# A token-mixer kernel whose four compute engines get their instructions in another order

## The chip, the cores and the metric

One core of a Trainium2 chip runs the kernel. The metric is the device time of one execution in microseconds (us): the median of several runs, and the span of one profiled execution for everything inside it. TensorE (PE), VectorE (DVE), ScalarE (ACT), GpSimd (POOL) and the DMA queue of SyncE (SP) each run their own instructions in program order, and wait for each other by semaphores.

## The reference, cut to what matters

For x of shape (4, 2048, 256) in float32, four residual layers follow each other:

```python
x = x + attn_a(layernorm(x))   # per-head decay scan over time, RMS norm, @ o_w.T
x = x + ffn(layernorm(x))      # x @ W.T plus one of four low-rank experts, picked by a router softmax
x = x + attn_b(layernorm(x))   # qkv of 16 heads x 64; softmax over the FIRST axis (4 entries); @ w_out.T; residual inside
x = x + ffn(layernorm(x))      # the same weights again
```

Softmax and attention of attn_b run over the four batch entries at one time step, so a block of 128 time steps is independent of the others but for the state of the scan in attn_a.

## The kernel before

The 2048 time steps are cut into 16 blocks of 128. A block goes through five stages, k=4 (load, first statistics) down to k=0 (second FFN, store); in slot t an engine works on block t+k-1 in stage k, so five blocks are in flight and slot t=-3 is the first, t=16 the last. Slots t=2 to 11 run in a loop of two slots, the others are written out (`run_slots`). In each engine's `slot` the order of its work is written by hand as `if on[k]:` pieces; `wait(sem, k)` waits for the block of stage k. All five stages are on from t=1 to t=12, and PE's four (k=0 to 3) from t=1 to t=13.

What the names of the steps mean, with their lines in the kernel before:

- `rest(0)` (small<-W_FFN,XT, L421): router products of the first FFN. DVE `keep_rest`, ACT `norms`, POOL `router_logits`, DVE `maximum`, POOL `router_choice` and `router_gate` follow; `gate_T(0)`, ACT `keep_gT(0)` (hgT, L707) and `up(0)` (L443) end that FFN.
- `qkv_group(par, g)` (L393, six matmuls): group g writes one of three PSUM banks, chosen by `QKV_BANK`. For half h of the heads, the ten groups are three key differences, four queries, three value differences. Queries are read by DVE `product` (QK, L1294) and `total` (SC, L1301); keys and values by ACT `keep_qkv` (L680).
- `below_maximum(h)` (SM L1308, SD L1310), ACT `softmax_exp(h)` (SE L715), `probabilities(h)` (PR L1318), POOL `pv(h,i)` (PV<-V,PR L949) and `add_last_key(h,i)` (L957), PE `o_transposes(h,i)` (L451), ACT `high_oT`, DVE `low_oT` (OT_LO L1278), PE `out_project(i)` (acc<-W_OUT, L459), DVE `add_attn_b` (L1270) with `minus_mean(3)` (NM L1214): attention b.
- `statistics(x, 2)` (BS, MV, NM L1208, VE), POOL `attn_b_scales`, ACT `attn_b_rows` (L721), PE `transposes(XN, ln_T[2])` (L402), ACT `keep_xlT`, POOL `differences` (XD L982), ACT `high_d`, POOL `low_d` (DLO L991, semaphore `dl_ready`): the operand of the key groups; `low_x` (XL L987) that of the queries.
- `scan` (Y L1225, carry L1229), ACT `squares` (YSQ L687), POOL `sum_of_squares` (L962), PE `project` (L409, L413), DVE `mean_square` (MS L1232), POOL `rms_scale` (RMS L966), DVE `add_attn_a` (L1238): attention a.

Of the kernel before, what the change touches and what calls it, by code (L numbers as in the profile page):

```python
# [37 lines left out]
def token_mixer_stack(nc, x, out, ident, same_head, log_decay, qk, norm_w, o_wT, w_qkvT, w_v, w_outT,  # L38
# [6 lines left out]
    with ctx:  # L45
# [209 lines left out]
        QKV_BANK = (0, 1, 2, 2, 1, 2, 1, 2, 0, 1, 0, 1, 0, 2, 0, 1, 1, 0, 0, 2)  # L255
# [91 lines left out]
        def _(pe):  # L347
# [130 lines left out]
            def slot(t, at, par, n):  # L478
                wait, ends = waiter(pe, t, at)
                on = stages(t)  # L480
                if on[1]:
                    wait(qkv_kept[12], 1)
                    qkv_group(par, 14)
# [3 lines left out]
                if on[1]:  # L487
                    wait(qkv_kept[9], 1)
                    qkv_group(par, 15)
                if on[3]:  # L490
# [4 lines left out]
                if on[0]:  # L495
                    wait(ffn_added[0], 2)
                    ends(acc_users, 0)
                    out_project(0)
                if on[1]:
                    qkv_group(par, 13)  # L500
# [10 lines left out]
                if on[2]:  # L511
                    wait(ln_rows[2], 2)
                    wait(scanned, 3)
                    ends(tp1_users, 2)
# [3 lines left out]
                if on[1]:  # L518
                    wait(qkv_kept[14], 1)
                    qkv_group(par, 17)  # L520
                    wait(qkv_kept[15], 1)
                    qkv_group(par, 16)
# [9 lines left out]
                if on[1]:  # L532
                    wait(qkv_kept[13], 1)
                    qkv_group(par, 19)
                    wait(qkv_kept[17], 1)
                    qkv_group(par, 18)
                if on[0]:
                    wait(ln_rows[3], 0)
                    wait(oT_kept[0], 1, 0)
                    transposes(XN3, ln_T[3])  # L540
                if on[2]:
                    wait(dl_ready, 2)
                    wait(qkv_kept[16], 1)
                    if t == -1:
                        pe.wait_ge(weights_ready, 4)
                    qkv_group((par + 1) % 2, 1)
                    wait(qkv_kept[19], 1)
                    qkv_group((par + 1) % 2, 2)
                if on[0]:
                    wait(xT_ready[1], 0)  # L550
                    wait(ms_ready, 3)
                    rest(1)
                if on[2]:
                    wait(qkv_kept[18], 1)
                    qkv_group((par + 1) % 2, 0)
                if on[1]:
                    o_transposes(0, 1)
                if on[2]:
                    wait(xl_ready, 2)
                    wait(qkv_kept[1], 2)  # L560
                    qkv_group((par + 1) % 2, 4)
                if on[1]:
                    wait(pv_added[0], 1, 2)
                    o_transposes(0, 2)
                if on[2]:
                    wait(qkv_kept[2], 2)
                    qkv_group((par + 1) % 2, 3)
                if on[0]:
                    wait(x1_ready, 3)
                    base(1)  # L570
                if on[1]:
                    wait(pv_added[0], 1, 3)
                    wait(oT_kept[0], 1, 1)
                    o_transposes(0, 3)
                if on[2]:
                    qkv_group((par + 1) % 2, 10)
                if on[0]:
# [3 lines left out]
                if on[2]:  # L581
                    wait(qkv_kept[4], 2)
                    qkv_group((par + 1) % 2, 11)
                if on[1]:
                    wait(pv_added[1], 1, 0)
                    wait(hgT_kept[1], 0)
                    ends(tp0_users, 6)
                    o_transposes(1, 0)
                if on[2]:
                    wait(qkv_kept[3], 2)  # L590
                    qkv_group((par + 1) % 2, 5)
                    wait(qkv_kept[10], 2)
                    qkv_group((par + 1) % 2, 8)
# [4 lines left out]
                if on[0]:  # L598
                    wait(hgT_kept[1], 0)
                    up(1)  # L600
                if on[2]:
                    wait(qkv_kept[11], 2)
                    qkv_group((par + 1) % 2, 6)
# [3 lines left out]
                if on[1]:  # L607
                    wait(pv_added[1], 1, 1)
                    ends(tp1_users, 7)
                    o_transposes(1, 1)  # L610
# [890 lines left out]
```

## Time and profile before

| | us |
|---|---|
| median of 3 runs | 1182.16 (1182.02 to 1182.46) |
| the profiled execution's own time | 1180.43 |
| its span, first to last instruction | 1178.6 |
| PE busy in the span | 1068.9 (91%) |
| DVE busy | 948.8 (81%) |
| POOL busy | 908.7 (77%) |
| ACT busy | 578.9 (49%) |

The profiled execution is 1.7 us below the median, and 1.83 us of its time lie outside the span. Times of rows below are us from the start of the span. In a timeline row the first number is the start, the second the length, "xN" merges N instructions, and brackets at the end hold the idle time before and what released the engine. Matmuls overlap in their records; the time a matmul takes from the next one is the distance between starts.

### The profile page before, as it was taken

To read this page: it belongs to the slowest core of one execution; us is meant where nothing else is said; L and a number is where in the kernel's file an instruction comes from. 1 tells how busy PE (TensorE), PEld (TensorE's weight loads), DVE (VectorE), ACT (ScalarE), POOL (GpSimd) and SP (SyncE) were. 2 spreads that over 40 slices of the span, in tenths; PEclk is the share of its full clock that TensorE was granted. 3 is DMA by queue.
4 is the path that set the end of the run, shared out by engine and by line. 5 is a ranking of instruction groups with operands and counts; after the bars stand their busy time and mean duration, and the time that the engine had idled before them with its cause. 6 is when DMAs were issued, how large, how long until landed. Compare 5 with 4: busy or idle time off the path is not lost.

```text
span 1178.6 us, 18938 instructions
## 1 busy us (share of the span) xinstructions
PE 1068.9 (91%) x6762; PEld 779.0 (66%) x6762; DVE 948.8 (81%) x1553; ACT 578.9 (49%) x1449; POOL 908.7 (77%) x1131
## 2 busy tenths in 40 slices
PE   2549799999999999999999999999999999999974
PEld 2435467776776767776776767776776767766663
DVE  3247899898989899898979898898979798797721
ACT  1335354636364654636364654636373755544312
POOL 1244878889788878889788878789787978788662
PEclk9769899999999999999999999999999999999986
DMA  6000000100000000100000000100000000000000
GB/s 244 1 0 19 1 18 2 36 1 19 19 18 18 18 18 0 36 0 18 18 18 18 18 18 0 36 0 18 18 18 19 18 19 2 18 1 20 1 18 18
DMA packets 20024, 23.51 MB, mean 20 GB/s; under 512 B 1693, under 2 KB 18698, under 8 KB 19850
## 3 DMA queue, kind: packets, MB, share of 16 engines
q1 hardware_dynamic: 19978, 22.91, 5.9%
q8 instruction: 27, 0.44, 0.2%
q14 instruction: 19, 0.16, 0.0%
HBM read 14.52 MB, written 8.39 MB: 19 GB/s over the span
## 4 chain that ended last, share of the span: by engine, by line
DVE 37%; PE 31%; POOL 12%; issue 12%; ACT 7%; DMA 0%; SPq 0%; DVEq 0%; POOLq 0%; ACTq 0%
PE qkv_ps L393 9%; DVE QK L1294 7%; PE acc L459 6%; DVE SC L1301 6%; DVE OT_LO L1278 4%; PE acc L413 4%; POOL PV L949 4%; DVE Y L1225 4%; DVE BS L1203 3%; PE small L421 3%; PE tp L402 3%; DVE SD L1310 3%; POOL XL L987 2%; DVE NM L1208 2%; PE tp L451 2%
## 5 line engine op out<-in xcount | busy, mean ns | idle before, releaser
L949 POOL TENSOR_TENSOR PV<-V,PR 128x1536 f32<-128x1536 f32 x128 | 352.7, 2761 | 11.8 <-DVE PR L1318 11.8
L1294 DVE TENSOR_TENSOR QK<-K,qkv_ps 128x1536 f32<-128x1536 f32 x128 | 222.4, 1748 | 4.6 <-PE qkv_ps L393 1.8
L1301 DVE TENSOR_REDUCE SC<-QK 128x24 f32<-128x1536 f32 x128 | 221.5, 1741 | 0.7
L710 ACT ACTIVATE OT_HI<-tp 128x512 f16<-128x512 f32 x128 | 75.1, 587 | 232.2 <-PE tp L451 232.2
L957 POOL TENSOR_TENSOR PV<-PV 128x512 f32<-128x512 f32 x128 | 162.8, 1273 | 5.0
L393 PE MATMUL qkv_ps<-W_HI,DHI 128*128 128x512 f16 x384 | 146.2, 381 | 1.1 <-DVE QK L1294 0.8
L393 PE MATMUL qkv_ps<-W_HI,DLO 128*128 128x512 f16 x384 | 146.1, 381 | 0.0
L393 PE MATMUL qkv_ps<-W_LO,DHI 128*128 128x512 f16 x384 | 146.1, 380 | 0.0
L459 PE MATMUL acc<-W_OUT_HI,OT_HI 128*128 128x256 f16 x512 | 140.4, 274 | 2.5 <-DVE OT_LO L1278 2.4
L451 PE MATMUL tp<-identity,PV 128*128 128x128 f32 x1024 | 135.3, 276 | 7.5 <-DVE carry L1229 3.5
L459 PE MATMUL acc<-W_OUT_LO,OT_HI 128*128 128x256 f16 x512 | 140.2, 274 | 0.0
L459 PE MATMUL acc<-W_OUT_HI,OT_LO 128*128 128x256 f16 x512 | 140.2, 274 | 0.0
L451 PEld LDWEIGHTS tp<-identity,PV 128*128 128x128 f32 x1024 | 119.9, 144 | 27.3 <-issue 10.3
L1278 DVE TENSOR_TENSOR OT_LO<-tp,OT_HI 128x512 f16<-128x512 f32 x128 | 86.1, 683 | 39.0 <-ACT OT_HI L710 39.0
L393 PE MATMUL qkv_ps<-W_HI,XH 128*128 128x512 f16 x256 | 97.4, 381 | 0.0
L393 PE MATMUL qkv_ps<-W_LO,XH 128*128 128x512 f16 x256 | 97.3, 380 | 0.0
L393 PE MATMUL qkv_ps<-W_HI,XL 128*128 128x512 f16 x256 | 97.1, 379 | 0.0
L905 POOL TENSOR_TENSOR RS<-VE,m_half 128x4 f32<-128x4 f32 x48 | 49.0, 1020 | 52.5 <-ACT VE L667 36.0
L402 PE MATMUL tp<-identity,XN 128*128 128x128 f32 x384 | 53.8, 286 | 30.0 <-ACT XN L673 16.9
L680 ACT ACTIVATE V<-qkv_ps 128x512 f32<-128x512 f32 x96 | 57.0, 594 | 44.9 <-PE qkv_ps L393 44.7
L663 ACT ACTIVATE junk_rows<-X,NM 128x256 f16<-128x256 f32 x128 | 63.2, 497 | 25.0 <-DVE NM L1214 25.0
L402 PEld LDWEIGHTS tp<-identity,XN 128*128 128x128 f32 x384 | 46.1, 148 | 40.4 <-issue 28.3
(152 smaller groups left out, 2256.6 us busy)
## 6 DMA issues: line engine op xcount, KB each, us to landing
X<-in_x SPq DMA_DIRECT2D x16, 512.0 KB, 3.9
out_x<-X SPq DMA_DIRECT2D x16, 512.0 KB, 2.9
PV<-in_w_qkvT SPq DMA_DIRECT2D x3, 1024.0 KB, 10.7
FFN<-in_w_v SPq DMA_DIRECT2D x1, 1024.0 KB, 4.8
V<-in_w_outT SPq DMA_DIRECT2D x1, 768.0 KB, 6.6
W_FFN<-in_w_ffnT SPq DMA_DIRECT2D x1, 335.0 KB, 3.5
WO_A<-in_o_wT SPq DMA_DIRECT2D x1, 256.0 KB, 2.8
V<-in_w_outT SPq DMA_DIRECT2D x1, 256.0 KB, 6.7
```

The costliest lines, as they stand in the source:

```text
L393: mm = pe.matmul(qkv_ps[QKV_BANK[g]][:, :], a[:, c, i, :], w[:, c, col:col + FH], start=n == 0, stop=n == 3 * ND - 1)
L402: mm = pe.transpose(tp[:, c, s * P:(s + 1) * P], src[:, s, c * P:(c + 1) * P], identity[:, :])
L451: mm = pe.matmul(tp[:, (S * h + i) % 2, q * P:(q + 1) * P], PV[:, i, j, q * P:(q + 1) * P], identity[:, :], is_transpose=True, start=j == ...
L459: mm = pe.matmul(acc[:, s, :], o[:, c, s * P:(s + 1) * P], w[:, c, :], start=n == 0, stop=n == 3 * NF - 1)
L663: a = act.activation(junk_rows[:, s, :], src[:, s, :], ACT.Square, bias=NM[k][:, s:s + 1], accum_out=MV[k][:, s, 1:2])
L680: act.activation(dst, qkv_ps[QKV_BANK[g]][:, :], ACT.Copy, scale=(O_SCALE if kind == "v" else 1.0 / W_SCALE) / W_SCALE).then_inc(qkv_kept[ ...
L710: act.activation(OT_HI[:, S * h:S * h + S, i * P:(i + 1) * P], tp[:, (S * h + i) % 2, :].rearrange("p (q n) -> p q n", q=NF // 2), ACT.Cop ...
L949: pool.tensor_tensor(PV[:, i, :, :].rearrange("p j (g d) -> p j g d", g=HH), V[h][:, :, :].rearrange("p j (g d) -> p j g d", g=HH), PR[h][ ...
L957: pool.tensor_tensor(PV[:, i, 1, :], PV[:, i, 1, :], PV[:, i, 2, :], ALU.add).then_inc(pv_added[h], 1)
L1278: dve.tensor_tensor(OT_LO[:, S * h:S * h + S, i * P:(i + 1) * P], tp[:, (S * h + i) % 2, :].rearrange("p (q n) -> p q n", q=NF // 2), OT_H ...
L1294: dve.tensor_tensor(QK[i % 2][:, :, :], K[h][:, :, :], qkv_ps[QKV_BANK[g]][:, None, :].broadcast_to([P, NKEY, FH]), ALU.mult).then_inc(qkv ...
L1301: summed[i % 2] = mark(dve.tensor_reduce(SC[h][:, i, 1:4, :], QK[i % 2][:, :, :].rearrange("p j (g d) -> p j g d", g=HH), AX.X, ALU.add))
```

## The change

Every step and its arithmetic stay. The order of steps in the four `slot` functions is another, and with it the waits and the PSUM bank of each group. In DVE's function the slot begins elsewhere, so that many steps carry a stage one higher and stand in a slot one lower; that alone moves nothing. SP is unchanged. The core of the diff (PE's first, then ACT's, POOL's and DVE's; further moves of groups, transposes and keeps are left out):

```diff
-        QKV_BANK = (0, 1, 2, 2, 1, 2, 1, 2, 0, 1, 0, 1, 0, 2, 0, 1, 1, 0, 0, 2)
+        QKV_BANK = (2, 1, 0, 1, 0, 0, 2, 1, 0, 2, 0, 1, 2, 1, 0, 1, 2, 1, 2, 0)
...
                 if on[2]:
                     wait(dl_ready, 2)
-                    wait(qkv_kept[16], 1)
+                    wait(qkv_kept[19], 1)
...
-                    qkv_group((par + 1) % 2, 1)
-                    wait(qkv_kept[19], 1)
-                    qkv_group((par + 1) % 2, 2)
...
+                    qkv_group((par + 1) % 2, 2)
+                if on[0]:
+                    wait(xT_ready[1], 0)
+                    rest(1)
...
                 if on[3]:
                     wait(ln_rows[1], 3)
-                    wait(oT_kept[1], 1, 0)
+                    wait(oT_kept[0], 1, 3)
                     transposes(XN, ln_T[1])
...
-                    wait(s_ready[0], 1)
-                    softmax_exp(0)
                 if on[2]:
                     wait(hgT_done[0], 2)
                     keep_gT(0)
                     if t == -1:
                         high_weights()
...
+                if on[1]:
+                    wait(s_ready[0], 1)
+                    softmax_exp(0)
+                    wait(qkv_done[12], 1)
+                    keep_qkv(12)
+                    keep_qkv(10)
                 if on[3]:
                     wait(scanned, 3)
                     squares()
                     if t == -2:
                         temperature()
-                if on[2]:
+                if on[0]:
+                    wait(oT_done[1], 0, 3)
+                    high_oT(1, 3)
+                if on[2]:
+                    wait(ln_scale[2], 2)
+                    attn_b_rows(x_of(2))
...
                 if on[1]:
                     settle()
+                    wait(pv_done[0], 1, 0)
+                    add_last_key(0, 0)
+                    settle()
+                    pv(0, 2)
+                    settle()
                     wait(pv_done[0], 1, 1)
                     add_last_key(0, 1)
+                    settle()
+                    wait(oT_done[1], 0, 3)
+                    pv(0, 3)
+                    settle()
+                    wait(pv_done[0], 1, 2)
+                    add_last_key(0, 2)
...
+                if on[3]:
+                    settle()
+                    wait(ms_ready, 3)
+                    rms_scale()
                 if on[2]:
                     settle()
                     wait(dh_ready, 2)
                     low_d(DLO[(par + 1) % 2], DHI[(par + 1) % 2])
...
+                    add_attn_b(wait, 1, R[par], n, t)
+                if on[2]:
+                    wait(qkv_done[13], 2)
+                    product(1, 0)
+                    wait(qkv_done[16], 2)
+                    product(1, 3)
+                    wait(oT_high[0], 2, 0)
+                    low_oT(0, 0)
+                    total(wait, 2, 1, 3)
+                    total(wait, 2, 1, 0)
+                if on[4]:
+                    wait(projected, 4)
+                    mean_square()
```

On POOL, in the loop, these rows stood from the second half of attention b's scales to `low_x` (PV<-V,PR is `pv`, PV<-PV is `add_last_key`, RS and NR are `row_scale(3)`):

```order
L949 TENSOR_TENSOR PV<-V,PR 128x1536
L272 ISA
L957 TENSOR_TENSOR PV<-PV 128x512
L962 TENSOR_TENSOR YSQ<-YSQ 128x512
L272 REGISTER_ALU
L957 TENSOR_TENSOR PV<-PV 128x512
L982 TENSOR_TENSOR XD<-XLT 128x768
L905 TENSOR_TENSOR RS<-VE,m_half 128x4
L906 TENSOR_TENSOR NR<-NM,RS 128x4
```

And in the kernel after the change, from the same place on:

```order
L950 TENSOR_TENSOR YSQ<-YSQ 128x512
L272 ISA
L945 TENSOR_TENSOR PV<-PV 128x512
L937 TENSOR_TENSOR PV<-V,PR 128x1536
L272 REGISTER_ALU
L945 TENSOR_TENSOR PV<-PV 128x512
L937 TENSOR_TENSOR PV<-V,PR 128x1536
L272 REGISTER_ALU
L945 TENSOR_TENSOR PV<-PV 128x512
L893 TENSOR_TENSOR RS<-VE,m_half 128x4
L894 TENSOR_TENSOR NR<-NM,RS 128x4
L970 TENSOR_TENSOR XD<-XLT 128x768
```

The fourth `pv` of the half came behind `low_d` before and now stands ahead of `differences`; right behind the second piece come RMS, then DLO, which stood in the opposite order with that `pv` between them.

On DVE, these rows stood in the loop from `add_attn_b` to `below_maximum(1)`:

```order
L1270 SCALAR_TENSOR_TENSOR X,MV<-acc,R 128x256 x4
L1214 TENSOR_SCALAR NM<-MV 128x4
L1294 TENSOR_TENSOR QK<-K,qkv_ps 128x1536
L1301 TENSOR_REDUCE SC<-QK 128x24
L1294 TENSOR_TENSOR QK<-K,qkv_ps 128x1536
L272 ISA
L1278 TENSOR_TENSOR OT_LO<-tp,OT_HI 128x4x128
L1232 TENSOR_SCALAR MS<-small 128x4
L1301 TENSOR_REDUCE SC<-QK 128x24
```

After the change the same place reads:

```order
L1257 SCALAR_TENSOR_TENSOR X,MV<-acc,R 128x256 x4
L1201 TENSOR_SCALAR NM<-MV 128x4
L1281 TENSOR_TENSOR QK<-K,qkv_ps 128x1536 x2
L272 ISA
L1265 TENSOR_TENSOR OT_LO<-tp,OT_HI 128x4x128
L1288 TENSOR_REDUCE SC<-QK 128x24 x2
L1219 TENSOR_SCALAR MS<-small 128x4
```

One more `total` (SC) now stands ahead of `mean_square` (MS).

## Rows read from the trace of the kernel before

**Rows 1.** Windows over all engines: stretch, its length, busy time by engine, clock

```profile
331.50:991.85 660.35, 645.32 (x4201) 471.69 (x4201) 589.61 (x951) 354.28 (x901) 562.38 (x701) 1.00 0.05 16
```

**Rows 2.** Timeline of PE in one slot of the loop

```profile
560.08 1.91 PE L421 MATMUL small<-W_FFN,XT 128*128 128x83 f32 x16
561.82 1.04 PE L451 MATMUL tp<-identity,PV 128*128 128x128 f32 x8
562.70 0.38 PE L393 MATMUL qkv_ps<-W_HI,DHI 128*128 128x512 f16 x1
...
563.99 1.03 PE L466 MATMUL acc<-W_VO,XLT 128*128 128x256 f32 x4
...
574.28 0.61 PE L443 MATMUL acc<-W_UP,hgT 96*128 96x256 f16 x4 [0.82 <-ACT hgT L707]
...
583.89 1.06 PE L451 MATMUL tp<-identity,PV 128*128 128x128 f32 x8 [0.30 <-DVE carry L1229]
...
587.73 0.28 PE L459 MATMUL acc<-W_OUT_HI,OT_HI 128*128 128x256 f16 x1 [0.15 <-DVE OT_LO L1278]
...
623.71 1.06 PE L402 MATMUL tp<-identity,XN 128*128 128x128 f32 x8 [0.46 <-DVE OT_LO L1278]
...
626.35 1.91 PE L421 MATMUL small<-W_FFN,XT 128*128 128x83 f32 x16
```

**Rows 3.** Timeline of DVE in the same slot

```profile
574.57 0.26 DVE L1318 TENSOR_TENSOR PR<-SE,SI 128x96 f32<-128x96 f32 x1
...
578.04 2.44 DVE L1208 TENSOR_SCALAR NM<-MV 128x4 f32<-128x4 f32 x1
...
583.65 3.42 DVE L1294 TENSOR_TENSOR QK<-K,qkv_ps 128x1536 f32<-128x1536 f32 x2
586.98 0.69 DVE L1278 TENSOR_TENSOR OT_LO<-tp,OT_HI 128x512 f16<-128x512 f32 x1
587.59 3.40 DVE L1301 TENSOR_REDUCE SC<-QK 128x24 f32<-128x1536 f32 x2
...
592.40 0.17 DVE L1214 TENSOR_SCALAR NM<-MV 128x4 f32<-128x4 f32 x1
...
599.25 0.16 DVE L1232 TENSOR_SCALAR MS<-small 128x4 f32<-128x4 f32 x1 [0.97 <-PE acc L413]
```

**Rows 4.** Timeline of POOL in the same slot

```profile
573.39 1.26 POOL L957 TENSOR_TENSOR PV<-PV 128x512 f32<-128x512 f32 x1
574.98 5.48 POOL L949 TENSOR_TENSOR PV<-V,PR 128x1536 f32<-128x1536 f32 x2 [0.32 <-DVE PR L1318]
...
588.92 1.27 POOL L962 TENSOR_TENSOR YSQ<-YSQ 128x512 f32<-128x512 f32 x1
...
597.80 1.64 POOL L991 TENSOR_TENSOR DLO<-XD,DHI 128x768 f16<-128x768 f32 x1
...
602.12 1.06 POOL L966 TENSOR_TENSOR RMS<-MS,m_half 128x4 f32<-128x4 f32 x1
```

**Rows 5.** Instructions of line L1214: count, duration ns min/median/max

```profile
L1214 DVE TENSOR_SCALAR NM<-MV x32: 169/170/2230, 34.8 to 1151.0; 128x4 f32<-128x4 f32 x32
```

**Rows 6.** Timelines of DVE, ACT and PE at the second slot

```profile
73.23 0.17 DVE L1229 COPY carry<-Y 128x8 f32<-128x8 f32 x1
72.29 2.08 ACT L721 ACTIVATE XN<-X,NR,R 128x256 f32<-128x256 f32 x4 [8.04 <-POOL NR L978]
83.70 1.32 ACT L687 ACTIVATE YSQ<-Y,c_gain 128x512 f32<-128x512 f32 x2
86.48 1.05 PE L409 MATMUL small<-ones,YSQ 128*128 128x1 f32 x8 [1.53 <-POOL YSQ L962]
92.82 0.16 DVE L1232 TENSOR_SCALAR MS<-small 128x4 f32<-128x4 f32 x1 [19.41 <-PE acc L413]
```

**Rows 7.** Timelines of PE and POOL: a later ramp slot, and the drain

```profile
130.45 1.97 PE L402 MATMUL tp<-identity,XN 128*128 128x128 f32 x8 [7.11 <-ACT XN L721]
1108.92 1.04 POOL L905 TENSOR_TENSOR RS<-VE,m_half 128x4 f32<-128x4 f32 x1 [4.24 <-ACT VE L667]
```

More of the change, by code:

```diff
@@ L487, in slot @@
                 if on[1]:
-                    wait(qkv_kept[9], 1)
+                    wait(qkv_kept[11], 1)
                     qkv_group(par, 15)
+                    qkv_group(par, 12)
+                if on[0]:
+                    wait(ffn_added[0], 2)
+                    ends(acc_users, 0)
+                    out_project(0)
                 if on[3]:
@@ L494, in slot @@
                         sim_sums()
[L495 to L498, printed above, removed]
                 if on[1]:
-                    qkv_group(par, 13)
+                    wait(qkv_kept[10], 1)
+                    qkv_group(par, 14)
                 if on[0]:
@@ L794, in slot @@
                         high_weights()
+                if on[1]:
+                    wait(s_ready[0], 1)
[3 more added lines that the diff above has]
+                    keep_qkv(10)
+                if on[3]:
+                    wait(scanned, 3)
+                    squares()
+                    if t == -2:
+                        temperature()
                 if on[0]:
@@ L799, in slot @@
                     wait(ln_scale[2], 2)
-                    wait(ln_T[0], 3)
                     attn_b_rows(x_of(2))
@@ L817, in slot @@
                     high_oT(0, 0)
-                    keep_qkv(17)
+                if on[2]:
+                    residual(x_of(2), R[(par + 1) % 2])
+                if on[0]:
+                    wait(ln_scale[3], 0)
+                    rows(X3, XN3, 3)
                 if on[2]:
@@ L1428, in slot @@
                     product(0, 0)
-                if on[4]:
-                    head_statistics(4, x_of(4), (par + 3) % 2, n)
+                    total(wait, 2, 0, 1)
+                if on[0]:
+                    wait(ffn_done[1], 0)
+                    add_ffn(X3, 1)
                 if on[1]:
+                    wait(oT_high[1], 1, 0)
+                    low_oT(1, 0)
                     wait(oT_high[0], 1, 3)
@@ new lines, in slot @@
+                if on[3]:
+                    wait(rest_done[0], 3)
+                    keep_rest(0)
+                if on[2]:
+                    total(wait, 2, 0, 2)
+                    wait(vo_done, 2)
+                    add_value_0(R[(par + 1) % 2])
+                if on[3]:
+                    wait(lg_ready[0], 3)
+                    maximum(0)
+                    wait(e_ready[0], 3)
+                    router_sum(0)
+                if on[1]:
+                    wait(oT_high[1], 1, 2)
+                    low_oT(1, 2)
@@ new lines, in slot @@
+                if on[2]:
+                    total(wait, 2, 0, 3)
+                    below_maximum(0)
+                    wait(exp_ready[0], 2)
+                    probabilities(0)
+                if on[3]:
+                    wait(ffn_done[0], 3)
+                    add_ffn(x_of(3), 0)
+                    wait(ffn_added[0], 3)
+                    statistics(x_of(3), 2)
+                    if t == -2:
+                        low_weights()
+                if on[4]:
+                    wait(ln_T[0], 4)
+                    wait(scanned, 3)
+                    scan()
+                    if t == -3:
+                        ffn_weights()
```

334 lines of the change are left out of this document (120 added, 214 removed).

## The prediction

> **What bounds the kernel now.** I read the windows first. Ten slots of the loop take 660.35 us, 66.04 each, and PE is busy for 645.32 of them [rows 1]: PE idles 1.5 us in a slot, so in the steady part the most that a perfect order can win is 1.5 us x 12 full slots = 18 us. I then read PE's timeline for what those idle stretches are. In the slot from 560.08 there are four, 0.82 (ACT's hgT), 0.30 (DVE's carry), 0.15 and 0.46 (DVE's OT_LO) [rows 2]; the last is that long in only one slot of two, which leaves the mean of 1.5. So PE is nearly full, but its waits all end on DVE or on what DVE releases. That makes the period a loop through the engines, and I split it at three rows. A: from the start of rest(0) at 560.08 to the end of PR at 574.57 + 0.26 = 574.83, 14.75 us. B: from there to out_project(3) at 587.73, 12.90. C: from there to the next rest(0) at 626.35, 38.62 [rows 2, 3]. The sum, 66.27, is this slot; with the mean of 0.23 instead of 0.46 us for its last wait it is the 66.04.
>
> The last thing to see is that some DVE instructions take far longer than they should. NM of L1208 takes 2.44 us at 578.04, on 128x4 elements, and ends at 580.48; POOL's two `pv` run from 574.98 to 580.46 [rows 3, 4]. NM of L1214 takes 0.17 at the median and 2.23 at most [rows 5]; at 592.40, with no `pv` running, 0.17 [rows 3]. The multiplies of QK that read PSUM show nothing of it. So a small DVE instruction on SBUF waits until POOL's running instruction ends. The Trainium skill (page "SBUF — State Buffer", section "Who interferes with whom") says that DVE in a 2-port mode, or with two SBUF inputs, and GpSimd hold a shared port pair for a whole instruction while the other fully blocks. By that rule, the trace agrees (2.44 against 0.17); if instead NM kept its 0.17 wherever POOL stands, the sum below would be that of the first rival.
>
> **The change part by part, in the steady slot.** (1) ACT now keeps hgT before softmax_exp(0). The 0.82 us that PE waited for hgT goes, since a whole group stands between gate_T(0) and up(0) and ACT is free. But SE, and with it PR, now comes after gate_T(0), and POOL's leg is the same as before: router, pv(1,3), add_last_key(1,3), which ended at 573.39 + 1.26 = 574.65, 14.57 after rest(0) [rows 4]. PR reads SBUF twice, so it ends no earlier than that plus 0.26. A is 14.5 to 14.9; I take 14.6, as maximum(0) comes a little earlier in DVE's new order.
>
> (2) B is the same chain in the same order: PR, add_ffn, statistics with NM blocked until the second `pv` ends, scan, two products, low_oT(1,3). 12.9. The wait that left hgT is now at out_project(3) or one step ahead of it.
>
> (3) C without waits is 38.62 - 0.62 (the gap between starts at 623.71) = 38.0. The new order has one qkv group fewer in C (562.70 to 563.99, 1.29) and one o_transposes more (561.82 to 562.70, 0.88) [rows 2]: 37.6.
>
> (4) The new wait in C is at the first key group, which waits for dl_ready. Take the start of out_project(3) as 0. NM of minus_mean(3) is asked for at 592.40 - 587.73 = 4.67, as before, since nothing ahead of it moved. POOL: the carry released PE at 583.89, 3.84 ahead of 0 [rows 2]; squares now run at once (1.32 [rows 6]), sum_of_squares from -2.4 to -1.1 (1.27), then add_last_key to 0.2 (1.27), pv to 2.9 (5.48 / 2 = 2.74), add_last_key to 4.2, pv(0,3) from 4.2 to 6.9 [rows 4]. Before the change POOL had nothing running at 4.67; now NM falls into pv(0,3) and is blocked 2.2 us. DVE goes on at 6.95: two products (583.65 to 586.98, 3.33), low_oT (0.61, 586.98 to 587.59), and two totals (3.40) where one stood before [rows 3]: MS from 14.3 to 14.45, against 599.25 - 587.73 = 11.5 before. RMS (1.06) now stands ahead of DLO (1.64) [rows 4]: dl_ready at 17.1. PE: MS waited for project, which ended near 599.2, that is 11.4 [rows 3]; out_project(3), transposes, two groups, o_transposes and project stand in C as before. Two groups, transposes (0.88, as o_transposes) and a group follow: 11.4 + 2.6 + 0.9 + 1.3 = 16.1 [rows 2]. PE waits 1.0 us. Bounds: 0 if NM is not blocked, 1.9 if another POOL instruction (up to 1.3 or 2.7) ends behind DVE's again; the value is the nearest rows' sum.
>
> (5) The wait of transposes(XN, ln_T[1]) for OT_LO stays, in one slot of two, since up(1), add_ffn and two low_oT still stand ahead of it: 0.2 mean.
>
> Steady sum: 14.6 + 12.9 + 37.6 + 1.0 + 0.2 = 66.3, against 66.04: 0.26 x 12 = 3 us slower. With its parts' bounds, 65.5 to 67, it is -6 to +11.
>
> **The ramps.** In slot t=-1 ACT now waits for scanned (73.23 + 0.17 = 73.4), squares for 1.32, and only then makes attn_b_rows, which started at 72.29 [rows 6]: 74.8, 2.5 later, and PE's value weights and transposes behind it. Squares being done, the 1.53 us wait for YSQ at 86.48 goes [rows 6]: project is 1.0 later. MS at 92.82 becomes 93.8; RMS and DLO now follow it (0.3 for the hand-overs, 1.06, 1.64): the first key group at 96.8, against 92.8 just behind project: +4.0. In slot t=0 that lateness reaches transposes at 130.45 through up(0), with a wait there of 7.11 us already [rows 7]. From there PE has no stage-0 work and gains part of it back. I take +3 at the start of the steady part (bounds 0, if that slack absorbs it, and 5). In the drain POOL idles 4.24 us at 1108.92 for VE [rows 7] with pv(0,3) behind it; pv now runs inside that. Most of it was hidden: I take -2 (bounds 0 and -4.2). Edits at nothing: the loads wait for R as before and residual stands earlier on ACT; a load has most of a slot to land; the QKV banks change with the groups, and the kept groups precede the new ones by over 2 us in my layout.
>
> **Sum.** 3 + 3 - 2 = 4 us slower. Against the profiled execution's own 1180.43 that is 1184.4; the median is 1.73 above that execution, which gives 1186. What a measurement of this kernel can tell from no change is about 0.2%, 2.4 us: 1179.8 to 1184.5.
>
> **The rivals.** (a) Faster: NM slips through. The overlap is 4.2 to 4.67, half a microsecond; if POOL is 0.5 later, NM waits only for the end of add_last_key, MS comes at 12.2, dl_ready at 14.9, ahead of PE's 16.1. The period is 65.3, -0.74 x 12 = -9, with the ramps -8: 1174. For it: the margin is small. Against it: POOL and DVE both follow the same carry, so they shift together. (b) Faster still: DVE's order leaves PE no wait: 1.5 x 12 = 18 less, ramps even: 1165. Against it: A and B alone hold the period, unless PR is no longer behind POOL's leg. (c) The change does nothing measurable: ramps recover and the period stays 66.0 to 66.1: 1182. For it: gains and losses here are each under 1 us a slot. (d) Much slower: gate_T(1) waits too. In my layout hg_ready(1) comes within 0.1 us of gate_T(1), as pv(1,0), add_last_key and the router all follow low_x; each 0.5 us there costs 6 us, and 1 us gives 1198. It decides from 0.4 us per slot on.
>
> **How the numbers follow.** The forecast (1184.6 to 1191) 0.38; (c) 0.22; (a) 0.22; (b) 0.08; (d) 0.10. Faster is (a) and (b), 0.30; same 0.22; slower the forecast and (d), 0.48. For 8 in 10 the range goes from 1171, a little past (a), to 1195, halfway into (d).
>
> **What would show each step.** In PE's timeline: no wait of up(0) for hgT; a wait near 1 us for DLO ahead of the first key group (4); waits of 0.2 to 1 us for carry or OT_LO around out_project (2). In DVE's: NM behind add_attn_b over 2 us instead of 0.17. On ACT: YSQ ahead of the XN of L721, and in slot t=-1 XN 2.5 us later. A window over ten slots of 663 us. It is wrong if that NM takes 0.2, if DLO is ready ahead of PE, or if the first key group starts before 95 us.

## The result, and the profile after

The change makes the kernel slower: 1200.2 us median of 4 runs (1199.5 to 1203.3) against 1182.17 (4 runs), a ratio of 1.0157 with a 95% interval of 1.0139 to 1.0175. Forecast were 1186 and a range up to 1195: the direction was right, the size wrong by 14 us. The profiled execution took 1203.27, its span is 1201.2 us against 1178.6, so its rows have 22.6 us to explain.

I cut both spans at the start of `project` in slots t=1 and t=13. Up to the first cut: 203.2 after, 199.2 before, +3.9. The 12 slots between: 803.7 and 792.5, +11.3. From there to the end: 194.3 and 186.9, +7.4. Forecast were +3, +3 and -2.

Windows of the kernel after over ten slots, as in [rows 1] (stretch, length, busy time by engine, clock):

```profile
334.75:1006.91 672.16, 650.75 (x4203) 468.92 (x4202) 576.40 (x951) 356.58 (x902) 563.19 (x701) 0.99 0.05 17
```

The stretch is 67.2 us a slot, where the prediction wanted 66.3. PE's busy time is up by only 5.4 us where the stretch is up by 11.8. In PE's timeline `project` follows `project` by 65.3 or 66.1 us in most slots, but by 69.6, 70.2, 69.4 and 69.9 in four, t=3, 5, 7 and 9: those at whose end the loop of two slots jumps back. There, in PE's timeline (first `gate_T(0)`, the last step of a slot, then the next slot's first groups):

```profile
377.01 0.38 PE L427 MATMUL tp<-identity,hg 128*96 128x128 f16 x4
380.26 0.39 PE L393 MATMUL qkv_ps<-W_HI,DHI 128*128 128x512 f16 x1 [2.87 <-issue]
...
383.45 0.39 PE L393 MATMUL qkv_ps<-W_HI,XL 128*128 128x512 f16 x1 [0.84 <-issue]
...
515.84 0.61 PE L393 MATMUL qkv_ps<-W_HI,DHI 128*128 128x512 f16 x1 [2.83 <-issue]
```

"issue" means that PE waited for nothing that the profile shows. DVE then waits for PE (its timeline):

```profile
382.21 1.23 DVE L1249 SCALAR_TENSOR_TENSOR X<-acc,X 128x1024 f32<-128x1024 f32 x1 [2.90 <-PE acc L443]
...
389.31 3.08 DVE L1212 TENSOR_TENSOR_SCAN Y<-decay,carry,tp 128x128 f32<-128x128 f32 x8 [3.34 <-PE tp L402]
```

The list of DMA queues (packets, MB, share) has one line that changed, first the kernel before, then after:

```profile
q8 instruction: 27, 0.44, 0.2%
```

```profile
q8 instruction: 63, 1.03, 0.4%
```

36 packets more of 16 KB each, 9 for each of the loop's 4 jumps back: PE fetches its loop again. That is an inference here; the next section tests it.

Between the jumps the forecast can be read against one slot. PE:

```profile
435.45 1.91 PE L421 MATMUL small<-W_FFN,XT 128*128 128x83 f32 x16
...
458.80 1.06 PE L451 MATMUL tp<-identity,PV 128*128 128x128 f32 x8 [0.28 <-DVE carry L1216]
...
462.64 0.28 PE L459 MATMUL acc<-W_OUT_HI,OT_HI 128*128 128x256 f16 x1 [0.15 <-DVE OT_LO L1265]
...
479.50 0.39 PE L393 MATMUL qkv_ps<-W_HI,DHI 128*128 128x512 f16 x1 [0.63 <-POOL DLO L979]
```

DVE, and POOL from pv(0,3) on:

```profile
448.37 1.37 DVE L1305 TENSOR_TENSOR PR<-SE,SI 128x96 f32<-128x96 f32 x1
...
452.76 2.63 DVE L1195 TENSOR_SCALAR NM<-MV 128x4 f32<-128x4 f32 x1
...
467.31 2.06 DVE L1201 TENSOR_SCALAR NM<-MV 128x4 f32<-128x4 f32 x1
...
476.53 0.15 DVE L1219 TENSOR_SCALAR MS<-small 128x4 f32<-128x4 f32 x1
```

```profile
466.58 2.76 POOL L937 TENSOR_TENSOR PV<-V,PR 128x1536 f32<-128x1536 f32 x1
...
476.82 1.01 POOL L954 TENSOR_TENSOR RMS<-MS,m_half 128x4 f32<-128x4 f32 x1 [1.79 <-DVE MS L1219]
477.80 1.65 POOL L979 TENSOR_TENSOR DLO<-XD,DHI 128x768 f16<-128x768 f32 x1
```

In this slot, t=4, A, from rest(0) to the end of PR, is 14.29 (forecast 14.6, not under 14.5); B, to out_project(3), 12.90 (12.9); C, to the next rest(0) at 501.76, 39.12 (38.8 with its waits). The sum is 66.31 (66.3). In the slots t=6, 8, 10 and 11 PR ends at 13.17 and the slot takes 65.3: what makes the two kinds is taken up under "The statistics' NM". `minus_mean(3)`'s NM takes 2.06 where it took 0.17 [rows 3], held by `pv(0,3)`. The wait at up(0) [rows 2] is gone.

### The profile page after: what moved, and what is told of

Its sections match the earlier page's. It is cut to its first block, busy times and chain, and to the rows that moved or that the text cites. A ratio compares the mean times of both kernels' runs of the same rounds, so it can differ in the third digit from the quotient of the medians.

```text
span 1201.2 us, 18890 instructions
## 1 busy us (share of the span) xinstructions
PE 1078.1 (90%) x6762; PEld 775.8 (65%) x6762; DVE 938.3 (78%) x1553; ACT 581.8 (48%) x1449; POOL 909.9 (76%) x1131
## 4 chain that ended last, share of the span: by engine, by line
PE 47%; DVE 29%; issue 10%; POOL 9%; ACT 4%; DMA 0%; SPq 0%; POOLq 0%; DVEq 0%; ACTq 0%
PE qkv_ps L393 19%; DVE SC L1288 7%; DVE QK L1281 6%; PE acc L436 6%; PE tp L451 5%; PE acc L459 5%; DVE Y L1212 4%; PE small L421 4%; PE tp L402 3%; DVE X L1257 2%; POOL PV L937 2%; DVE OT_LO L1265 1%; DVE PR L1305 1%; PE acc L466 1%; POOL DLO L979 1%
## 5 line engine op out<-in xcount | busy, mean ns | idle before, releaser
L1281 DVE TENSOR_TENSOR QK<-K,qkv_ps 128x1536 f32<-128x1536 f32 x128 | 219.5, 1745 | 6.1 <-PE qkv_ps L393 5.5
L393 PE MATMUL qkv_ps<-W_HI,DHI 128*128 128x512 f16 x384 | 148.7, 387 | 23.2 <-POOL DLO L979 11.6
L1265 DVE TENSOR_TENSOR OT_LO<-tp,OT_HI 128x512 f16<-128x512 f32 x128 | 86.2, 684 | 16.8 <-ACT OT_HI L699 14.9
L669 ACT ACTIVATE K<-qkv_ps 128x512 f32<-128x512 f32 x96 | 54.8, 591 | 86.2 <-PE qkv_ps L393 86.1
L393 PEld LDWEIGHTS qkv_ps<-W_HI,DHI 128*128 128x128 f16 x384 | 38.0, 99 | 66.5 <-POOL DLO L979 18.7
```

What stands on the lines that cost most here:

```text
L393: mm = pe.matmul(qkv_ps[QKV_BANK[g]][:, :], a[:, c, i, :], w[:, c, col:col + FH], start=n == 0, stop=n == 3 * ND - 1)
L1265: dve.tensor_tensor(OT_LO[:, S * h:S * h + S, i * P:(i + 1) * P], tp[:, (S * h + i) % 2, :].rearrange("p (q n) -> p q n", q=NF // 2), OT_H ...
L1281: dve.tensor_tensor(QK[i % 2][:, :, :], K[h][:, :, :], qkv_ps[QKV_BANK[g]][:, None, :].broadcast_to([P, NKEY, FH]), ALU.mult).then_inc(qkv ...
```

## The experiments

The runs are named e1 to e17; what was expected of each stands in a block ahead of its result. All ratios are against runs of the kernel before on the same chip.

**Is it code loading?** A wait that is long satisfied moves the loop in PE's program and changes nothing else.

```diff
                 pe.wait_ge(head_loaded, 16 * N_LOADS[0])
+                for _ in range(80):
+                    pe.wait_ge(head_loaded, 16 * N_LOADS[0])
```

> The kernel after the change, with 80 waits that are long satisfied put on PE ahead of the loop, where PE idles for the first loads; the compiler folds them to 40 instructions. They move the loop by 40 instructions in PE's program and change nothing else. Theory (code loading): the stops of about 4.3 us at the loop's back edge come from PE fetching its own loop again, because the loop's 1714 instructions span one block of 256 more than before; moved by 40 they span as many as in the kernel before. Expected: 27 or 28 packets on the instruction queue in place of 63, no stop at the back edge, 1183 us (1180 to 1186). Rival (order): the stop is a wait of the new order that the records do not show; then moving the loop changes nothing: 1200 us, 63 packets.

e1: 1188.39 us (1185.1 to 1192.6), ratio 1.0048 (1.0031 to 1.0066), above the 1180 to 1186 expected. The instruction queue shows 27 packets again, no gap by "issue" is left in the loop, no slot exceeds 66.3. The rival is out: PE did fetch its loop again, and where the loop stands decided it. 12 us of the 18 go, and the time lies in the range forecast for the change.

> The kernel before the change, with 160 satisfied waits (80 instructions) put on PE ahead of its loop. Theory (code loading): moved by 80 the old loop too spans a block more, and fetches itself again at each of the 4 back edges: 63 packets, about 4.3 us at each, 1199 us (1194 to 1203). Rival (order): the old order has no such stop wherever it lies: 1182 us, 28 packets.

e2: 1195.12 us, 1.0123 (1.0099 to 1.0148). The old kernel too can be made to fetch again, but the time is right for another reason than the theory's: 36 packets instead of 63, one reload in the profiled execution, with a gap of 3.90 us; that slot took 70.2 instead of 66.1. The other 8.2 us of the 12.4 between this span and that of the kernel before lie ahead of t=1: the 160 waits themselves, for `project` starts first at 33.9 us instead of 26.1. The other executions took 1194.3 to 1200.2 us and leave room for more reloads, but only this one, of 1192.8, was profiled.

> Control: the kernel before the change, with 80 satisfied waits (40 instructions) ahead of its loop. Moved by 40 the old loop still spans the old number of blocks. Theory (code loading): 1182 us and 28 packets; if the waits themselves cost something, as a rival to both e1 and e2 has it, this run shows it, at 1183 to 1186.

e3: 1185.39 us, 1.0025 (1.0015 to 1.0034), 27 packets. The waits cost something: `project` starts first at 29.5 us instead of 26.1. So e1 holds 3 us that are not the change's.

**Undoing the new wait.** POOL's pv(0,3) goes back behind low_d (on e1):

```diff
-                    settle()
-                    wait(oT_done[1], 0, 3)
-                    pv(0, 3)
...
                     low_d(DLO[(par + 1) % 2], DHI[(par + 1) % 2])
+                if on[1]:
+                    settle()
+                    wait(oT_done[1], 0, 3)
+                    pv(0, 3)
```

> As e1, and POOL's pv(0,3) goes back behind low_d, where the kernel before had it. Theory (the new wait of the prediction's step 4): with no pv running when DVE comes to minus_mean(3), that instruction takes 0.17 us instead of 2.06, mean_square comes about 2 us earlier, low_d is no longer behind pv, and PE's wait of 0.63 us for DLO at the first key group goes: 0.6 us a slot over 12 slots, 7 us under e1. Rival: pv(0,3) now delays low_x and the second half's pv by 2.7 us, and the time comes back there: as e1 or up to 8 us over it.

e4: 1203.24 us, 1.0176 (1.0153 to 1.0199): 15 over e1, twice what the rival allowed. The wait for DLO is gone and that NM is short (0.58, not the 0.17 expected), but PE now waits at gate_T(1) for hg, whose router stands behind the late pv. Two other NM of the slot got longer, from 0.75 to 2.57 and from 1.09 to 2.59. DVE and PE of e4:

```profile
471.88 0.58 DVE L1204 TENSOR_SCALAR NM<-MV 128x4 f32<-128x4 f32 x1
```

```profile
498.73 0.42 PE L429 MATMUL tp<-identity,hg 128*96 128x128 f16 x4 [1.85 <-POOL hg L934]
```

Slots took 66.4 to 67.2. Given the rest of the new order, the early pv(0,3) is a gain although it makes NM wait: the new wait is real, and this move does not undo it for less than it costs.

**The waits out of the way, and a deeper shift.** The waits now stand in slot t=-1, ahead of `wait(ln_rows[2], 2)`, where PE idles for 15 us and more.

> As e1, but the 80 satisfied waits stand in slot t=-1, where PE idles 17 us for ACT's XN, instead of ahead of the first matmul. Theory: in e3 the waits themselves cost 3.3 us (the first project came at 29.5 us in place of 26.1) and here they are hidden; no stops at the back edges, 27 packets: e1 less 3.3 us, 1185 us (1183 to 1187). Rival: e3's 3.2 us come from the loop's place in the program, not from the waits at its head: then 1188 us as e1.

e5: 1189.26 us (1188.0 to 1190.8), 1.0064 (1.0051 to 1.0077). In the profile the theory holds (`project` first at 26.0, span 1186.9 against e1's 1190.5), in the medians the rival does. e1's runs differ among themselves by 7.5 us, more than the 3.3 in question; I leave it open. What e5 gives is the clean profile of the new order without reloads: 202.9 up to t=1, 789.3 for the 12 slots, 194.7 to the end.

> The kernel before the change with 240 satisfied waits (120 instructions) in slot t=-1, where PE idles 15 us. Theory (code loading by blocks of 256 instructions of 64 bytes): e2, moved by 80, ended only a few instructions behind a block's start and fetched itself again at one back edge of the profiled run; moved by 120 the loop's end lies some 50 to 80 instructions inside that block, and it fetches itself again at every back edge, like the kernel after: 63 packets, 4 stops of about 4.2 us, 1199 us (1196 to 1202). Rival: the stops in e2 were chance and belong to no place: 27 to 36 packets and 1183 to 1190 us.

e6: 63 packets and four gaps, as forecast, in the old kernel; but 1186.76 us, 1.005 (1.0038 to 1.0062), where 1199 was expected. PE at the first jump back of e6, and the windows of 7 us over its gap and behind it:

```profile
377.66 0.39 PE L393 MATMUL qkv_ps<-W_HI,XH 128*128 128x512 f16 x1 [2.18 <-issue]
```

```profile
372.00:379.00 7.00, 4.82 (x27) 3.49 (x26) 5.55 (x8) 1.22 (x3) 6.43 (x9) 1.00 0.02 5
379.00:386.00 7.00, 7.00 (x54) 5.24 (x53) 6.30 (x18) 0.00 (x0) 6.43 (x7) 1.00 0.01 2
```

The slot takes 66.9 instead of 66.1. That a reload happens at every jump of this execution is settled; what it costs is another question, and e16 takes it up:

> The kernel after with 320 satisfied waits (160 instructions) in slot t=-1, which puts its loop as far behind a block's start as that of e6: it fetches itself again at each back edge, 63 packets, with one stop of 2.2 us. Question: why a back edge costs the kernel after 4.1 us and e6 only 0.75. Theory A (order): the old order has 1.5 us of waits per slot that take up a stop, the new one has 0.6, and its back edge lies where DVE waits for up(0); so here a stop of 2.2 costs some 1.6 to 2.2 us: 4 times that over e5, 1196 us. Theory B (place): the second stop of 0.84 and the length of the first decide, and here too an edge costs 0.75: 1192.

e16: 1205.33 us, 1.0193 (1.0171 to 1.0214). One gap of 2.5 to 2.9 us at each jump, none behind it, and slots of 69.6 to 70.3. Theory B is out; theory A's sum is too low, most of all because it left out the clock. The gap from 649.46 to 652.10, a matmul behind it, and the window over both:

```profile
652.10 0.39 PE L393 MATMUL qkv_ps<-W_HI,DHI 128*128 128x512 f16 x1 [2.64 <-issue]
...
653.15 0.63 PE L393 MATMUL qkv_ps<-W_LO,DHI 128*128 128x512 f16 x1
```

```profile
649.00:656.00 7.00, 4.36 (x19) 2.02 (x17) 1.88 (x4) 0.79 (x2) 6.86 (x4) 0.77 0.02 5
```

The granted clock is 0.77 where e6 has 1.00: for part of this window PE runs at 1.2 GHz after its idle stretch (matmuls of 0.63 us instead of 0.38). That slot takes 69.95 instead of e5's 65.46, so the gap of 2.64 costs 4.5; the clock's part is some 1.6 (0.23 of 7 us). e6's gap of 2.2 left the clock alone and cost 0.8: the old order took up 1.4 us, and the waits for hgT, carry and OT_LO, 1.1 us in that slot of the kernel before, are gone.

The kernel after and e2 show that both matter, the order and the clock. In the kernel after the two gaps of t=3 (2.87 and 0.84, clock 1.00) cost 4.1, so the new order takes nothing up. In e2, which has the old order, the gap of 3.90 cost 4.1 too, since the clock fell there:

```profile
519.00:526.00 7.00, 7.00 (x41) 4.48 (x39) 4.75 (x16) 0.00 (x0) 4.91 (x4) 0.76 0.00 0
```

3.90, and 1.7 for the clock, less 4.1 leaves 1.5 taken up, as in e6. What makes the clock fall is open: it fell behind a gap of 2.46 in e16 and not behind one of 2.52 in e6 or of 2.87 in the kernel after.

**The drain.** On e5, in slots t >= 14 alone:

```diff
+                if on[1] and late:
+                    wait(qkv_kept[16], 1)
+                    qkv_group(par, 18)
                 if on[0]:
                     wait(ln_rows[3], 0)
                     wait(oT_kept[0], 1, 0)
                     transposes(XN3, ln_T[3])
...
                     rows(X3, XN3, 3)
+                if on[2] and late:
+                    residual(x_of(2), R[(par + 1) % 2])
...
                     low_d(DLO[(par + 1) % 2], DHI[(par + 1) % 2])
+                if on[1] and late:
+                    settle()
+                    wait(oT_done[1], 0, 3)
+                    pv(0, 3)
```

The drain before this, PE after the change, in slots 14 and 15:

```profile
1077.14 1.97 PE L402 MATMUL tp<-identity,FFN 128*128 128x128 f32 x8 [3.73 <-ACT FFN L662]
1133.55 1.94 PE L402 MATMUL tp<-identity,FFN 128*128 128x128 f32 x8 [2.64 <-ACT FFN L662]
1149.59 0.66 PE L427 MATMUL tp<-identity,hg 128*96 128x128 f16 x4 [5.02 <-POOL hg L932]
```

> e5, and in the last slots alone (t from 14 on) three moves back towards the old order: PE's group 18 ahead of transposes(XN3), ACT's residual behind rows(X3), POOL's pv(0,3) behind low_d and ahead of low_x. Theory (the missed term of the drain): the end is 7.5 us longer after the change because softmax_exp(1) stands behind keep_qkv(18), whose group stands behind transposes(XN3), which waits for FFN; so PR, pv(1,0) and behind it the router come late (hg was waited for 4.99 us), and because minus_mean(3) is held by pv(0,3) in slot 14. From project in slot t=13 to the end it should take 188 to 190 us instead of 194.5: 5 us under e5. Rival: PE's clock, lower in these slots because PE waits more, sets the length and the order does not: as e5, within 1.5 us.

e7: 1187.41 us, 1.0048 (1.0035 to 1.0061), 1.9 under e5; t=13 to the end takes 191.6, 3.1 less than e5 where 5 were hoped for, and the part up to t=1 took 0.9 more. In slot 15 the way from transposes(XN3) to gate_T(1) is 14.5 us, as in e3, against 16.0 in e1, and POOL's idle time of 7 us for PR is gone, though PE's wait for hg stays at 5.03. The three moves were made together, so their shares are not shown. One thing left is ACT's residual, which the change moved ahead of high_d, and PE behind it (ACT, then PE, of e7):

```profile
1061.14 2.06 ACT L724 ACTIVATE R<-X,NR,R1P 128x256 f32<-128x256 f32 x4
1063.10 0.83 ACT L739 ACTIVATE DHI<-XD 128x768 f16<-128x768 f32 x1
```

```profile
1065.77 0.39 PE L393 MATMUL qkv_ps<-W_HI,DHI 128*128 128x512 f16 x1 [3.39 <-POOL DLO L990]
```

**The ramp.** On e7, in slot t=-1 alone, `attn_b_rows` ahead of `squares`, and `rms_scale` behind `low_d`.

> e7, and in slot t=-1 alone ACT's attn_b_rows goes back ahead of squares, and POOL's rms_scale behind low_d. Theory (the prediction's ramp term): value weights start 2.5 us earlier, at 74.5, and PE's wait of 3.4 us for DLO ahead of the first key group shrinks to below 1; the steady part starts 3 us earlier: 3 us under e7, some 1177, below the 1182 of the kernel before. Rival: the wait of 7.2 us for XN in slot t=0 absorbs it, as it would absorb any lateness of slot -1: as e7, within 1 us.

e8: 1184.23 us, 1.0019 (1.001 to 1.0028): 3.2 under e7, as the theory said, but not 1177, which counted on a faster e7. `project` in t=1 starts at 199.1 instead of 203.8 in e7: the two moves together give back the whole ramp term, and slot 0 absorbed none of it. The wait for DLO ahead of the first key group is still 2.15.

**Three further edits of the new order.** e9 moves residual behind high_x everywhere; e10 adds mean_square ahead of the last total, e11 instead low_d ahead of rms_scale, e12 both.

> e8, and ACT's residual goes behind high_x in every slot; the change had moved it ahead of high_d, and the prediction put that edit at nothing. Theory: in the drain (slot 14) DHI starts at 1063.10 only because residual takes 1061.14 to 1063.20, and PE then waits 3.39 us for DLO; with residual behind, DHI comes 2 us earlier and the drain is 2 us shorter; in slot t=-1 the wait of 2.15 us for DLO shrinks by as much; the steady slots stay, since DLO waits there for RMS. 3 to 4 us under e8: 1180 to 1181. Rival: PE's wait in slot 14 moves on to transposes(XN3) or to rest(1), and nothing is won: as e8, within 1 us.

e9: 1184.91 us (1180.8 to 1186.2), 1.0034 (1.0022 to 1.0047): no faster. The drain is 1.5 us shorter, but slot t=0 takes 61.0 instead of 59.9, with a wait of 1.26 for OT_LO where e8 had 0.44. The profiled execution is the fastest of six, 4 us below the median: its 12 slots took 2.4 us less than e8's, for a reason that comes below.

> e9, and DVE's mean_square goes ahead of the last total, where the kernel before had it. Theory (the prediction's step 4): the wait of 0.62 us for DLO in each of 12 slots comes from mean_square, 1.7 us late behind the second total, and RMS ahead of DLO; with MS 1.7 us earlier the wait is gone and a slot takes 65.1 in place of 65.75: 7 us under e9. Rival: total(1,0) then ends 0.2 us later and with it softmax_exp(1) and the router of the second FFN; or the slot is held by the loop through PR and low_oT (parts A and B of the prediction), and the time saved at DLO comes back at out_project: as e9, within 2 us.

e10: 1184.63 us, 1.003 (1.0018 to 1.0042). The wait for DLO is gone; waits of 0.33 for FFN at rest(1) and 0.2 to 0.3 for hg stand in its place. The rival holds.

> e9, and POOL's low_d goes ahead of rms_scale, with PE waiting for mean_square as well as for DLO at that place, as a wait that DLO's place used to imply. Theory (step 4, its other half): DLO needs neither MS nor RMS, so it is ready some 3 us earlier and the wait of 0.62 us goes, 7 us under e9, if PE's wait for mean_square (1.3 us ahead of the first key group) costs nothing; rms_scale and add_attn_a come 1.6 us later at most. Rival: as in e10, the loop through PR and low_oT takes it back; or add_attn_a, late by 1.6 us, delays probabilities(1), and with it pv(1,0) and the router: 0 to 6 us over e9.

e11: 1195.2 us, 1.0121 (1.0106 to 1.0137): 10 over e9. PE waits 1.1 us for hg in each slot.

> e10 and e11 together. Theory: either one takes the whole wait of 0.62 us away, so together they give no more than one alone: as the better of e10 and e11, within 1 us; with mean_square early, rms_scale behind low_d is no later than in e9, which takes e11's risk away. Rival: if e10 or e11 leaves a part of the wait, both together are faster than either by 2 us or more.

e12: 1194.23 us, 1.0112 (1.0097 to 1.0128): together as e11, not as the better. Each way of taking the 0.6 us for DLO pays for it at the second router.

**The statistics' NM.** Slots without a reload are 65.5 or 66.0 us in e5. They alternate there, as the two slots of the loop do, but that is not the cause: t=11 and t=12 both take 66.0, and the kernel after has 65.3 in t=6, 8, 10 and 11. What differs is the time of NM in `statistics(x, 2)`, and before it that of PR. The same slot in e8 and in e9, DVE and then POOL, first e8:

```profile
440.18 1.36 DVE L1331 TENSOR_TENSOR PR<-SE,SI 128x96 f32<-128x96 f32 x1
...
444.57 2.63 DVE L1221 TENSOR_SCALAR NM<-MV 128x4 f32<-128x4 f32 x1
```

```profile
440.16 1.27 POOL L961 TENSOR_TENSOR PV<-PV 128x512 f32<-128x512 f32 x1
441.69 5.48 POOL L953 TENSOR_TENSOR PV<-V,PR 128x1536 f32<-128x1536 f32 x2 [0.26 <-DVE PR L1331]
```

And e9:

```profile
442.81 0.26 DVE L1328 TENSOR_TENSOR PR<-SE,SI 128x96 f32<-128x96 f32 x1
...
446.09 0.85 DVE L1218 TENSOR_SCALAR NM<-MV 128x4 f32<-128x4 f32 x1
```

```profile
442.81 1.38 POOL L958 TENSOR_TENSOR PV<-PV 128x512 f32<-128x512 f32 x1
444.16 5.47 POOL L950 TENSOR_TENSOR PV<-V,PR 128x1536 f32<-128x1536 f32 x2
```

DVE comes to PR within 0.1 us of POOL's start of add_last_key(1,3). Where PR is first it takes 0.26; where it is second it is held until POOL's instruction ends, 1.36, and all behind it on DVE comes 1.1 us later. NM then falls either into the first `pv` and slips in ahead of the second (0.85), or just behind the second one's start and is held until its end (2.63). In the kernel before PR was never held, and NM always was. No run takes the race at PR away, so that part is read from the traces alone. (In e9 NM was held in two of the twelve slots; its slots take 65.4 or 65.6 without that.) e13 and e14 take the second half of the race, at NM, away by one move, in the new order (on e8, with ACT's residual behind high_x in the last slots as well) and in the old one:

```diff
                     pv(0, 0)
-                    settle()
-                    pv(0, 1)
                 if on[2]:
                     settle()
                     wait(ln_var[2], 2)
                     attn_b_scales()
+                if on[1]:
+                    settle()
+                    pv(0, 1)
```

> e8, with ACT's residual behind high_x in the last slots alone, and POOL's attn_b_scales between pv(0,0) and pv(0,1) in place of behind both. Theory (port lock at the statistics): in the traces of e1 and e8 NM of statistics(x,2) takes 2.63 us in every second slot and 0.6 to 0.85 in the other, as it falls just behind or just ahead of the start of the second pv; the slots with 2.63 take 66.0 us and the others 65.5, and e9, where it took 0.85 throughout, had slots of 65.4. With the scales in between no pv can start ahead of it: NM at most 0.8 in every slot, all slots 65.4 to 65.5, 4 us off the steady part, and 1.5 us off the drain: 1178 to 1180. Rival: pv(0,1) and all that follows it on POOL come 4 us later and delay low_x and the router, as in e4: PE waits for hg at gate_T(1), slots over 66, 1186 or more.

e13: 1200.83 us, 1.0172 (1.0158 to 1.0186), against the theory. This NM is at most 0.85 everywhere, as it said, but DVE's next small instruction is caught:

```profile
589.45 1.97 DVE L1243 COPY carry<-Y 128x8 f32<-128x8 f32 x1
```

The new order's scan waits 1.99 us for PE's transposes, so the carry falls into the pv that has moved behind the scales (588.64 to 591.40). PE waits 1.4 us for it, or 1.7 where PR was held.

> The kernel before with that one move: attn_b_scales between pv(0,0) and pv(0,1). Theory (part B of the prediction, PR to out_project(3), which is 12.9 us with NM held for 2.44): DVE wins up to 1.8 us in every slot, PE's waits for carry and OT_LO (0.30, 0.15) go, and the period falls from 66.04 to between 65.1 and 65.6: 1174 to 1178. Rival: B does not set the period; PE's waits move to hgT, or pv late delays the o_transposes: 1182 or more.

e14: 1169.35 us (1168.9 to 1169.9), 0.99 (0.9885 to 0.9915), 12 us under the kernel before on the same chip and 31 under the kernel after. In the old order the scan does not wait, and the carry is through before pv(0,1) starts at 578.26. DVE of e14, and its ten slots:

```profile
573.74 0.17 DVE L1209 TENSOR_SCALAR NM<-MV 128x4 f32<-128x4 f32 x1
...
577.02 0.17 DVE L1230 COPY carry<-Y 128x8 f32<-128x8 f32 x1
```

```profile
329.30:981.60 652.30, 641.74 (x4203) 473.22 (x4202) 571.84 (x951) 354.35 (x901) 562.08 (x701) 1.00 0.05 16
```

**Step 1 alone, and with it.** In the old order, ACT's `keep_gT(0)` goes ahead of `softmax_exp(0)`.

> The kernel before with one part of the change alone: ACT's keep_gT(0) ahead of softmax_exp(0). Theory (step 1 of the prediction): PE's wait of 0.8 us for hgT at up(0) shrinks by the 0.3 us of softmax_exp; SE and PR come later by up to 0.5, and what PE won there it waits for again at the carry and OT_LO: 1182 us (1180 to 1184). Rival: PR is held by POOL's router leg and not by SE; then the 0.3 us stay won in each of 12 slots: 1178.

e15: 1182.08 us, 1.001 (1.0001 to 1.0019): nothing, as forecast. The wait for hgT is gone; 1.1 for the carry stand in its place.

> The kernel before with both single moves: e14's attn_b_scales between pv(0,0) and pv(0,1), and e15's keep_gT(0) ahead of softmax_exp(0). In e14 the last wait of a slot is the 0.7 to 0.8 us for hgT; in e15 that wait turned into 1.1 us for the carry, since NM was held for 2.6 us. Theory (the wait of step 1 is worth something once B is shorter): with NM free the carry comes 2.3 us earlier, so what e15 lost at the carry is not lost here: slots of 64.7 to 65.0, 1162 to 1166. Rival: PR, 0.6 us later, moves the scan, and the carry copy falls into pv(0,1) and is held for 2 us, as in e13: slots of 66, 1180 or more.

e17: 1165.46 us (1164.5 to 1165.8), 0.9869 (0.9852 to 0.9885). Slots of 64.7 to 65.1. The move that won nothing by itself is worth some 4 us once the carry no longer comes late. This is the fastest version, two moves away from the kernel before.

## Why the prediction was wrong

- **Step 1 (A): the wait right, the bound wrong.** The wait for hgT is gone. But A was put at 14.5 to 14.9 because PR was to end behind POOL's add_last_key(1,3). A is 14.29 where PR is held and 13.17 where it is not, in every second slot of e5: DVE now comes to PR 12.91 after rest(0), where it came at 14.4 to 14.7 before, and POOL's instruction starts at the same time, not long before. This is rival (a)'s mechanism, an instruction that slips through, at PR instead of at the NM that it named. e15 shows the worth of ACT's move by itself: nothing.
- **Step 2 (B) right where PR is held.** Then NM is held too and B is 12.9. In the other slots NM comes 1.1 us earlier and slips through, and PE waits neither for the carry nor, at out_project(3), for OT_LO.
- **Step 3 and step 4 right in size.** C is 39.12 against 38.8. NM behind add_attn_b takes 2.06 (forecast over 2), DLO is waited for 0.63 (1.0, bounds 0 and 1.9). e10 to e12 show that step 4's wait hides another.
- **Steady sum.** 66.31 in a slot with PR and NM held; from rest(0) to rest(0) in the slot without that in e5, 65.23. The 12 slots take 789.3 in e5 against 792.5 before: -3.2, not +3: the held slots are as forecast, and the others are the gain.
- **Ramps right in size.** +3.9 against +3, first key group at 96.38 against 96.8, value weights at 77.19, 2.8 later than before. e8 confirms the two causes taken together. A part that the sum lacks: behind its longer wait PE's first key groups ran at the lower clock, from 96.38 on seven matmuls some 0.43 us apart instead of 0.22, 1.5 us in all; slot 0 gave 1.2 back.
- **Drain: wrong, +7.4 against -2.** "Pv now runs inside that" is true of POOL and beside the point. The step failed where it looked at POOL alone: group 18 and its keep stood ahead of softmax_exp(1) and behind transposes(XN3), so PR, and with it pv(1,0) and the router behind it on POOL (which idled 7.07 us for PR), came late; NM of minus_mean(3) in slot 14 was held (2.35 in e5, 0.86 in e7, 0.17 before); and ACT's residual, which I had put at nothing, stood ahead of what PE waited for. e7 wins 3.1 us of it back and e9 a further 1.5; the rest, some 3 us, I have not taken apart.
- **Missing altogether: the reload.** The sum took the place of PE's loop in its program to be worth nothing, without a reason. In the profiles the reload is 803.7 - 789.3 = 14.4 us, 3.6 at each of four jumps (a slot with one is 3.9 to 4.7 us longer, and the slot behind three of them is 0.75 shorter, since PR and NM slip through there). The change puts PE's loop 32 instructions further forward in the compiled program and takes 6 out of the loop itself. None of my rivals had such a step; (d) came to 1198, near the result, for a wait at gate_T(1) that the full slots do not show beyond 0.2 us.

Check: -3.2 + 14.4 + 3.9 + 7.4 = 22.5 of the 22.6 us between the spans. That the forecast of 1186 meets e1's 1188 is partly chance: -3.2 and +7.4 missed in opposite directions, and e1 holds the 3 us of its waits.

## What the runs showed of the hardware

**A loop of PE can change from free to costly by where it stands.** The compiled loop has 1720 instructions before and 1714 after. Where it stands in PE's compiled program, in the eight kernels of this question:

| kernel | loop, instructions | packets | jumps with a gap |
|---|---|---|---|
| after | 1964 to 3677 | 63 | 4 |
| before | 1996 to 3715 | 27 | 0 |
| e1, e5 | 2004 to 3717 | 27 | 0 |
| e3 | 2036 to 3755 | 27 | 0 |
| e2 | 2076 to 3795 | 36 | 1 |
| e6 | 2116 to 3835 | 63 | 4 |
| e16 | 2124 to 3837 | 63 | 4 |

A shift by 32 to 72 instructions from where the kernel after has it gives no fetch, one by 112 (e2) one fetch in four, and 152 or 160 (e6, e16) all four. Packets are of 16 KB. This fits with a loop being kept where it touches 7 blocks of 16 KB and fetched again where it touches 8, with e2 ending just past a block's start; no trace shows the blocks' borders, so this reading is an inference, and why e2 fetched at one jump only is open. The Trainium skill (page "Runtime: NRT & Kernel Launch", section "Instruction fetch mechanics") says that PE holds 2048 instructions, filled in 16 KiB blocks of 256, and that a taken branch whose target isn't in the current two-page window forces a fetch of the target page before execution goes on. The packets of 16 KB agree with the blocks; by these figures a loop that touches 8 of them would fill all that PE holds and leave no room for a block fetched ahead, an estimate that no run tests. By the window of two pages the kernel before would have to fetch at each jump back over 1720 instructions, and it fetched at none; there the measurement decides.

**A gap costs what the path does not take up, plus the clock.** 2.2 us cost 0.8 in e6 at full clock; 3.9 cost 4.1 in e2, in the same order, and 2.6 cost 4.5 in e16, where the granted clock fell to 0.76 and 0.77 of full speed over 7 us.

**DVE and POOL race for each other's place.** The same PR took 0.26 or 1.36 us and the same NM 0.17, 0.85 or 2.63 us with nothing changed in them, and 0.1 us at PR picked 65.4 or 66.0 us for whole slots. The Trainium skill (page "SBUF — State Buffer", section "Who interferes with whom") says that of a DVE instruction in a 2-port mode and one of GpSimd the one that issues first has the shared ports for its whole length while the other is fully blocked, and that a DVE instruction with two SBUF inputs contends too. The traces agree: PR, which has two such inputs, took 0.26 where it was first and 1.36, to the end of POOL's instruction, where it was second. e14 gives a price: 0.8 us in each of 12 slots from one instruction of 0.17.

## What to carry to other kernels

When a change moves instructions ahead of or inside a long hardware loop (some 1700 instructions here), look at the instruction queue's packets first: a shift by 40 instructions was worth 12 us here, more than the whole change of order. Read each small instruction of DVE beside what POOL runs at that moment, and move the long POOL instruction rather than the short one; but check which small instruction falls into it next, and look upstream for the instruction at which the race begins. And cost the drain by its own chain over all engines, since there what was cover in a full slot is gone.
